# One attention kernel on one core: the first jobs get four PSUM banks and a new order, the direct products end in one VectorE pass, and the stack reads wait for the maxima rows

## What was changed

- The first 14 jobs take four banks in turn: `job_ps`, `o_ps` and the two halves of `pair_ps[2]`. Until step 12 the scores rotate over two of the `pair_ps` buffers instead of three. dq1 joins dq0 and dk0 ahead of step 0, and dk1, q0, k0, q1, k1, v0, v1 come one per step from step 0 on; coh0, coh1, z and zt of the first batch come earlier, fpair and flog later.
- A direct product goes through one ScalarE pass (masked, into a new buffer `dir_part`) and one VectorE pass of 128 partitions, in place of two of 16 partitions.
- A stack read waits for `max_loaded`, that is, until the maxima rows of earlier groups have landed. The loads of `x_raw` for batch 1, of `x_tok` and of `wo` change places in SyncE's order.

```diff
@@ -39,9 +39,11 @@
 JOB_STEPS = {"q0": -20, "k0": -18, "q1": -6, "k1": -4, "v0": -2, "v1": 4, "coh0": 6, "coh1": 10, "z": 11, "zt": 13,
              "max0": 9, "max1": 17, "max2": 25, "max3": 33, "field": 27,
              "tok0": 24, "tok1": 32, "tok2": 40, "tok3": 48, "back0": 34, "back1": 50, "out0": 52, "out1": 54}
-FIRST_STEPS = {"q0": 0, "k0": 1, "dq1": 2, "dk1": 3, "q1": 4, "k1": 5, "cond": 6, "norms": 7, "fpre": 8, "v0": 9,
-               "v1": 11, "fpair": 14, "flog": 15, "coh0": 16, "coh1": 18, "z": 19, "zt": 21}
-BEFORE = ["dq0", "dk0"]
+FIRST_STEPS = {"dk1": 0, "q0": 1, "k0": 2, "q1": 3, "k1": 4, "v0": 5, "v1": 6, "cond": 7, "norms": 7, "fpre": 8,
+               "max0": 9, "coh0": 10, "coh1": 11, "z": 13, "zt": 15, "fpair": 16, "flog": 18}
+BEFORE = ["dq0", "dk0", "dq1"]
+
+EARLY = 14
...
 EVENTS = events()
-SLOT = {event: n % 3 for n, event in enumerate(EVENTS)}
-AHEAD = {event: EVENTS[n - 3] for n, event in enumerate(EVENTS) if n >= 3}
+
+SLOT = {event: n % 2 if n < LEAD else (n - LEAD + 2) % 3 for n, event in enumerate(EVENTS)}
+AHEAD = {event: next((e for e in reversed(EVENTS[:n]) if SLOT[e] == SLOT[event]), None)
+         for n, event in enumerate(EVENTS)}
+
+
+def before_in_bank(job):
+
+    n = PLACE[job]
+    if n < EARLY:
+        return ORDER[n - 4] if n >= 4 else None
+    return ORDER[n - 1] if n > EARLY else last_early(0)
+
+
+def last_early(bank):
+    return ORDER[max(n for n in range(EARLY) if n % 4 == bank)]
+
 
...
+        dir_part = sb("dir_part", [P, 2, S], F32R)
...
-                "dq": (dir_lo_done, 4 * n + 2), "dk": (dir_lo_done, 4 * n + 4),
+                "dq": (dir_lo_done, 2 * n + 1), "dk": (dir_lo_done, 2 * n + 2),
...
             wait(eng, job_filled, PLACE[job] + 1)
 
-        def last_out(job):
-            return job[0].startswith("out") and job[1] == B - 1
+        def bank(job):
+            n = PLACE[job] % 4 if PLACE[job] < EARLY else 0
+            return (job_ps[:, :], o_ps[:, :], pair_ps[2][:, 0, :], pair_ps[2][:, 1, :])[n]
 
...
@@ -272,6 +291,8 @@
                 for side in range(2):
                     sp.wait_ge(side_written[side], 32 * (half + 1))
 
+                wait(sp, max_loaded, 16 * max(2 * half - 2, half))
+
...
@@ -294,18 +315,18 @@
                     sp.dma_start(out.rearrange("b (i p) e -> b p i e", p=P)[b][:, 2 * half:2 * half + 2, :],
                                  y[:, 2 * half:2 * half + 2, :]).then_inc(out_stored, 16)
 
+            load_x(1)
             write_qk(0)
             read_stack(0)
-            load_x(1)
             write_qk(1)
             read_stack(1)
-            load_tokens(0)
-            sp.dma_start(wo[:, :, :], woutT.rearrange("(k p) n -> p k n", p=P)).then_inc(ld_wo, 16)
             for b in range(B):
                 if b + 1 < B:
                     write_qk(2 * b + 2)
                     read_stack(2 * b + 2)
                 if b == 0:
+                    load_tokens(0)
+                    sp.dma_start(wo[:, :, :], woutT.rearrange("(k p) n -> p k n", p=P)).then_inc(ld_wo, 16)
                     sp.wait_ge(fatt_done, 1)
...
@@ -487,9 +508,11 @@
             def direct_high(job):
                 wait_job(act, job)
                 side, pair = "qk".index(job[0][1]), int(job[0][2])
-                m = COL_DIR + 2 * pair + side
-                nc.scalar.activation(stack[:, side, pair, :], job_ps[:, :], ACT.Identity,
-                                     bias=col[:, m:m + 1]).then_inc(dir_hi_done, 1)
+
+                m = COL_PART + 2 * pair + side
+                wait(act, dir_lo_done, 2 * pair + side - 1)
+                nc.scalar.activation(dir_part[:, side, :], bank(job), ACT.Identity, bias=col[:, m:m + 1],
+                                     scale=col[:, COL_MASK + side:COL_MASK + side + 1]).then_inc(dir_hi_done, 1)
 
             def qk_high(job):
...
@@ -622,26 +645,23 @@
                 side, pair = "qk".index(job[0][1]), int(job[0][2])
                 dve.wait_ge(dir_hi_done, 2 * pair + side + 1)
                 m = COL_DIR + 2 * pair + side
-                for a in range(2):
-                    r0 = 64 * a + (2 * HD if side == 0 else 0)
-                    part = stack[r0:r0 + HD, side, pair, :]
-                    nc.vector.scalar_tensor_tensor(out=part, in0=job_ps[r0:r0 + HD, :], scalar=col[r0:r0 + HD, m:m + 1],
-                                                   in1=part.bitcast(F32), op0=ALU.add,
-                                                   op1=ALU.subtract).then_inc(dir_lo_done, 1)
+                nc.vector.scalar_tensor_tensor(out=stack[:, side, pair, :], in0=bank(job), scalar=col[:, m:m + 1],
+                                               in1=dir_part[:, side, :].bitcast(F32), op0=ALU.add,
+                                               op1=ALU.subtract).then_inc(dir_lo_done, 1)
 
             def qk_low(job):
                 name, b = job
...
+            for name in ("dq0", "dk0"):
                 direct_low((name, 0))
             for n in range(LAST_STEP + 2):
                 if n < STEPS:
                     reduce_scores(n)
+                if n == 0:
+                    direct_low(("dq1", 0))
...
@@ -737,8 +759,8 @@
         @block.tensor
         def _(pe):
             def claim(job):
-                if PLACE[job]:
-                    wait(pe, *read_out(ORDER[PLACE[job] - 1]))
+                if before_in_bank(job):
+                    wait(pe, *read_out(before_in_bank(job)))
 
             def split_product(out_ap, stat, mov):
                 for n, (k, a, c) in enumerate(((0, 0, 0), (1, 0, 0), (0, 1, 0), (1, 1, 0), (0, 0, 1), (1, 0, 1))):
...
                     pe.wait_ge(fpairT_done, 1)
                     pe.wait_ge(ld_pe, 16)
-                    nc.tensor.matmul(job_ps[0:B, :], fpairT[:, :], pe_tab[:, :], start=True,
+                    nc.tensor.matmul(bank(job)[0:B, :], fpairT[:, :], pe_tab[:, :], start=True,
                                      stop=True).then_inc(job_filled, 1)
 
             def slot_free(event):
-                if event in AHEAD:
+                if AHEAD[event]:
                     kind, n = AHEAD[event]
                     pe.wait_ge(s_reduced if kind == "S" else exp_done, n + 1)
+                elif SLOT[event] == 2:
+                    for n in (2, 3):
+                        pe.wait_ge(*read_out(last_early(n)))
...
                     if i == 0:
-                        pe.wait_ge(dir_lo_done, 4 * (pair + 1))
+                        pe.wait_ge(dir_lo_done, 2 * (pair + 1))
                 elif u % 16 == 0 or u == 8:
...
                     pe.wait_ge(v_ready, gg + 1)
-                    wait(pe, o_raw_done, gg)
+                    if gg:
+                        pe.wait_ge(o_raw_done, gg)
+                    else:
+                        pe.wait_ge(*read_out(last_early(1)))
...
+
+    low = np.zeros((2, 2, 64), np.float32)
+    low[0, :, 2 * HD:3 * HD] = low[1, :, 0:HD] = 1.0
+    low = low.reshape(2, P)
...
-                           f(L0_cond_be1).reshape(2, P), bdir.reshape(4, P), bc2.reshape(1, P)]).T
+                           f(L0_cond_be1).reshape(2, P), bdir.reshape(4, P), bc2.reshape(1, P),
+                           np.where(low[[0, 1, 0, 1]] > 0, bdir.reshape(4, P), 0.0), low]).T
     arrays = {
```

More of the change, by code:

```diff
@@ L499, in qk_high @@
                 m = COL_BQK + 2 * side + half
-                nc.scalar.activation(qk_hi[:, side, :], job_ps[:, :], ACT.Identity,
+                nc.scalar.activation(qk_hi[:, side, :], bank(job), ACT.Identity,
                                      bias=col[:, m:m + 1]).then_inc(q_hi_done, 1)
@@ L530, in hidden @@
                     wait_job(act, ("z", b - 1))
-                nc.scalar.activation(hT[:, blk, :], job_ps[:, :], ACT.Tanh,
+                nc.scalar.activation(hT[:, blk, :], bank(job), ACT.Tanh,
                                      bias=percond[:, blk, b:b + 1]).then_inc(h_ready, 1)
@@ L540, in logit_exp @@
                     act.wait_ge(pool_step, 8)
-                nc.scalar.activation(ez[:, :], job_ps[:, 0:P], ACT.Exp, scale=-1.0,
+                nc.scalar.activation(ez[:, :], bank(job)[:, 0:P], ACT.Exp, scale=-1.0,
                                      bias=nbc2[:, 0:1]).then_inc(ez_done, 1)
@@ L560, in field_logits @@
                 act.wait_ge(fmax_done, 1)
-                nc.scalar.activation(fexp[:, :], job_ps[0:B, :], ACT.Exp, bias=fstat[:, 5:6],
+                nc.scalar.activation(fexp[:, :], bank(job)[0:B, :], ACT.Exp, bias=fstat[:, 5:6],
                                      accum_out=fstat[:, 6:7]).then_inc(fexp_done, 1)
@@ L581, in evacuate @@
                     wait_job(act, job)
-                    nc.scalar.activation(q_ss[:, :, :].rearrange("p n d -> p (n d)"), job_ps[:, 0:P],
+                    nc.scalar.activation(q_ss[:, :, :].rearrange("p n d -> p (n d)"), bank(job)[:, 0:P],
                                          ACT.Copy).then_inc(norms_done, 1)
@@ L636, in qk_low @@
                 m = COL_BQK + 2 * side + half
```

(28 more changed lines are left out.)

33 lines of the change are left out of this document (16 added, 17 removed).

## The program it belongs to

```python
qkv = (x @ Wqkv.T + bqkv).reshape(Bb, Ss, 3, H, HD).transpose(2, 0, 3, 1, 4)
q, k, v = (qkv[0], qkv[1], qkv[2])
attn = jax.nn.softmax(jnp.einsum('bhid,bhjd->bhij', q, k) / jnp.sqrt(jnp.float32(HD)), axis=-1)
coh = jax.nn.sigmoid(jnp.tanh(comb @ Wc1.T + bc1) @ Wc2.T + bc2).transpose(0, 2, 1)
mod = attn * coh[..., None]
mod = mod / (mod.sum(-1, keepdims=True) + 1e-08)
fp = _layernorm(jax.nn.relu(consciousness_state @ We1.T + be1) @ We2.T + be2, ln_g, ln_b)
fa = jax.nn.softmax(jnp.einsum('be,se->bs', fp, pe), axis=-1)
mod = (1.0 - fi) * mod + fi * fa[:, None, :, None]
out = jnp.einsum('bhij,bhjd->bhid', mod, v).transpose(0, 2, 1, 3).reshape(Bb, Ss, Ee)
return out @ Wout.T + bout
...
x = x + _L0_cond_ref(x, ...)
x = x + _L1_cond_ref(x, ...)     # linear in x: ifft(fft(x) * gate), two quaternion products
```

## Baseline

| | |
|---|---|
| median of 3 runs | 387.99 us (384.2 to 395.54) |
| the profiled execution's own time | 389.38 us |
| its span in the profile | 387.5 us |
| mean granted TensorE clock | 0.863 |
| busy: TensorE, VectorE, ScalarE, GpSimd | 77%, 52%, 46%, 41% |
| chain of waits: TensorE, DMA, VectorE | 59%, 19%, 15% |
| of that DMA, stack<-max_rows | 18% of the span |
| stack<-qk_scratch: 42 transfers of 256 KB, issue to landing | median 9.2 us |

### Its profile

The page is one execution under the profiler, slowest core; times in us unless marked ns, Lnnn a source line. Parts: engine busy times, 40 slices in busy tenths (PEclk is TensorE's granted clock), DMA queues, the critical chain, the costliest instruction groups (busy, mean ns, idle before and its releaser), DMA issues.

```text
span 387.5 us, 4229 instructions
## 1 busy us (share of the span) xinstructions
PE 298.6 (77%) x1559; PEld 141.4 (37%) x1559; DVE 201.1 (52%) x230; ACT 176.6 (46%) x214; POOL 157.9 (41%) x143
## 2 busy tenths in 40 slices
PE   3556677678499759993999299959994798998966
PEld 1221435333234234432444054325441443443324
DVE  5443445236176717580668337755775167786121
ACT  2111111245266527661467266634572367566840
POOL 4800201989999923300098240300790223029400
PEclk9966557579699969995999889998998599998996
DMA  7326359329403940168147900294349200020001
GB/s 241 113 81 111 106 111 116 100 83 138 108 3 121 129 77 3 54 123 96 55 136 136 137 1 3 108 124 68 110 97 121 55 3 0 3 83 2 1 0 54
DMA packets 16019, 31.09 MB, mean 80 GB/s; under 512 B 2232, under 2 KB 8248, under 8 KB 14656
## 3 DMA queue, kind: packets, MB, share of 16 engines
q1 hardware_dynamic: 15168, 30.15, 38.2%
q10 hardware_dynamic: 832, 0.69, 0.7%
HBM read 20.21 MB, written 10.49 MB: 79 GB/s over the span
## 4 chain that ended last, share of the span: by engine, by line
PE 59%; DMA 19%; DVE 15%; issue 3%; ACT 3%; DVEq 0%; ACTq 0%
DMA stack<-max_rows 18%; PE job_ps L745 15%; PE o_ps L944 12%; DVE maxima L618 10%; PE pair_ps L919 10%; PE pair_ps L932 8%; PE job_ps L840 4%; PE job_ps L757 4%; DVE qk_lo L637 3%; PE pair_ps L840 2%; DVE stack L628 2%; DMA x_raw<-xT 1%; PE job_ps L800 1%; PE job_ps L815 1%; ACT stack L491 1%
## 5 line engine op out<-in xcount | busy, mean ns | idle before, releaser
L618 DVE TENSOR_REDUCE maxima<-pair_ps 128x2 f32<-128x1024 f32 x128 | 155.8, 1223 | 135.1 <-PE pair_ps L919 134.9
L479 ACT ACTIVATE probs<-pair_ps 128x1024 f32<-128x1024 f32 x128 | 130.4, 1024 | 111.2 <-PE pair_ps L932 110.5
L932 PE MATMUL pair_ps<-stack 49*128 49x512 f32 x256 | 59.8, 466 | 50.4 <-DMA stack<-max_rows 44.8
L919 PE MATMUL pair_ps<-stack 48*128 48x512 f32 x256 | 69.1, 531 | 4.7 <-DVE stack L628 4.7
L944 PE MATMUL o_ps<-probs,vals 128*32 128x512 f32 x512 | 70.6, 624 | 1.5 <-ACT probs L479 0.8
L932 PEld LDWEIGHTS pair_ps<-stack 49*128 49x128 f32 x256 | 25.7, 199 | 69.4 <-DMA stack<-max_rows 47.8
L358 POOL TENSOR_TENSOR vals<-v_new,row 128x256 f32<-128x256 f32 x16 | 11.4, 730 | 90.5 <-ACT v_new L509 54.2
L919 PEld LDWEIGHTS pair_ps<-stack 48*128 48x128 f32 x256 | 26.5, 200 | 57.0 <-issue 41.4
L456 POOL TENSOR_TENSOR y<-amap,x_tok 128x1024 f32<-128x1024 f32 x4 | 9.5, 2379 | 74.8 <-DMA out<-y 74.7
L456 POOL TENSOR_TENSOR prod<-amap,x_tok 128x1024 f32<-128x1024 f32 x12 | 28.6, 2379 | 0.9
L745 PE MATMUL job_ps<-x_hi,w_hi 128*128 128x512 f32 x48 | 19.9, 500 | 6.2 <-DVE qk_lo L637 4.2
(11 more groups left out here) (108 smaller groups left out, 302.0 us busy)
## 6 DMA issues: line engine op xcount, KB each, us to landing
stack<-qk_scratch SPq DMA_DIRECT2D x42, 256.0 KB, 9.2
qk_scratch<-qk_hi SPq DMA_DIRECT2D x16, 256.0 KB, 2.0
qk_scratch<-qk_lo SPq DMA_DIRECT2D x16, 256.0 KB, 2.0
x_tok<-x SPq DMA_DIRECT2D x4, 512.0 KB, 12.4
out<-y SPq DMA_DIRECT2D x8, 256.0 KB, 2.1
x_raw<-xT SPq DMA_DIRECT2D x3, 512.0 KB, 4.6
fa_now<-fa_rows SPq DMA_DIRECT2D x4, 256.0 KB, 3.7
stack<-qk_scratch SPq DMA_DIRECT2D x6, 128.0 KB, 4.6
```

The costliest lines, as they stand in the source:

```text
L479: nc.scalar.activation(probs[:, t % 4, :, :], ps[:, :, :], ACT.Exp, scale=SCALE).then_inc(exp_done, 1)
L618: nc.vector.tensor_reduce(maxima[:, gg % 2, :, pair, i], pair_ps[SLOT["S", u]][:, :, :], AX_X, ALU.max, negate=True).then_inc(s_reduced, 1)
L919: ins = nc.tensor.matmul(pair_ps[SLOT["S", u]][:, a, :], stack[64 * a:64 * a + ROWS, 0, p, i * P:(i + 1) * P], stack[64 * a:64 * a + ROWS, ...
L932: ins = nc.tensor.matmul(pair_ps[SLOT["T", t]][:, a, :], stack[64 * a:64 * a + ROWS + 1, 1, p, j * P:(j + 1) * P], stack[64 * a:64 * a + R ...
```

## On the chip

New time over old: 0.7905, so faster.

The changed kernel takes 305.81 us (median of 4 runs, 303.91 to 308.48) where the kernel before took 386.98 us beside it. The ratio is 0.7905, with a 95% interval of 0.7814 to 0.7996. A second series gave 306.36 us and 0.7863 (0.7813 to 0.7913). The forecast was 326 us, in 312 to 346. A median is over all runs of a kernel; a ratio leaves out runs that are over 1.5% above the fastest of their kernel.

What follows compares the result with a forecast made beforehand. The prediction took the head's turns on one bank and maxima rows arriving behind stack reads to bound the kernel. Its sum: 388 - 18 (head) - 35 (waits) - 9 (slower clock) = 326 us, between 312 and 346.

Steps and rivals of the forecast that it cites:

- The reads behind the maxima rows: Steady part: maxima rows sent behind 1.5 MB of stack reads leave TensorE idle 39.9 us in six waits; 35 us gained.
- The clock behind the waits: After each of six waits for maxima rows, 12 matmuls run at a slower clock: about 1.5 us per wait, 9 us.
- The head: Up to the first transposed score, engines take turns on one bank; four banks bring it from 70.9 to 58 us.
- coherence work moved: In the head, coh0 and coh1 are done ahead of the first transposed score: 6 us of projections already done.
- Other side: Held reads queue behind one another and token loads, waits return elsewhere, time near 384 us; 0.04 for within 2%.

## Afterwards

### Why the prediction was wrong: right causes, the clock in the head mis-sized

The main cause of the outcome: the change takes away the idle time of TensorE in two places, and with it the lower clock. Idle time fell from 88.9 us (387.5 - 298.6) to 31.0 us (302.1 - 271.1), and the same 1559 matmuls were busy for 271.1 us in place of 298.6. That makes 57.9 + 27.5 = 85.4 us of span. In the median the kernel went from 387.0 to 305.8 us. Of the 27.5 us, 3 lie in the last 16 matmuls, where a second execution of the changed kernel was as slow as the kernel before, so these 3 us are not shown to be the change's doing.

- **The reads behind the maxima rows: right.** I said that 8 KB of maxima rows wait behind 1.5 MB of stack reads, and that letting the reads wait costs nothing. The kernel before with this one line added took 334.1 us, 55 us less, and its waits for maxima rows were gone. With half of the reads issued ahead it took 349.0 us; with the line taken out of the changed kernel, 370.3 us. I counted 35 of the 39.9 us of steady waits as gained; all 39.9 us were.
- **The clock behind the waits: right, somewhat small.** I had 9 us for six waits, from a projection that takes 2.86 us behind a wait and 1.69 us otherwise. With the waits left in place and TensorE kept busy in them, the kernel before gained 12 us behind these six and 3 us behind the first wait, which I had not counted, and took 374.8 us in all.
- **The head: the term that failed.** I summed the work ahead of the first transposed score with the durations of the old head, 3.5 us for a direct product, 2.9 us for a projection, 0.75 us for a score pair, and came to 58 us. It started at 42.7 us. Those durations were the ones of the lower clock (1.2 GHz), which the old head had in most of its time, since TensorE idled about 2 us at each turn: with one bank, the old order and matmuls put into these idle spells, the clock of the head was 0.97, where it was 0.65 without them. Back to back the four direct products took 9.6 us and not 14, and the eight projections 1.7 us each but one (2.87 us), some 15 us and not 23. TensorE was busy for 34.6 us ahead of the mark, where my sum had 52, and the clock of the head rose from 0.73 to 0.88. The old head had even shown the shorter duration, in two of its six projections (1.84 us at 23.89 us, 1.7 us at 64.02 us). I wrote that a busier head could bring the higher clock sooner and left it out. So this term was 15 us too long, the larger part of the 20 us by which the forecast was high. (The sum also had 18 us where its own terms, 13 us in the head and 6 of coherence work moved, make 19.) The rest lies behind the head: from the ninth to the 121st pair the kernel gained 43.4 us, where my terms give 38 as an estimate (five of the six waits, 33.4 us, end inside it; at 35 counted for 39.9 that is 29, and 9 us are the clock). And there are the 3 us of the last matmuls.
- **Banks and order.** Both were needed. In the changed kernel, putting the first jobs back on one bank cost 22 us (327.6 us); putting them back at their old steps, and the load of x for batch 1 behind the first stack read, cost 11 us (316.7 us). Of the order I had counted only 6 us of coherence work moved. The old order also makes the job fpair wait 6.3 us for GpSimd, and the late load makes TensorE wait 5.2 us.
- **The one VectorE pass.** I gave it no term of its own. With it undone alone the kernel took 309.65 us. The first transposed score came 2.4 to 2.8 us later, since VectorE came later to the q and k evictions and the first stack read was issued 2 us later; the rest is within what the changed kernel's own runs show.
- **Other side.** I feared that held reads would queue up and that waits would come back in another place. After the change one wait for a stack read is left, 2.7 us in the head. It did become the limit as soon as the head was made shorter still: with a coherence projection moved three steps up, the first transposed score came 4 us sooner, the read of the second half was 4.05 us late at step 16, and the time was 308.2 us, no better.

On the clock, the Trainium skill, "TensorE: Matmul & The Clock Gate", Part 1, says that "the default state is throttled, and activity releases the throttle". By that rule both the denser head and the missing waits return the clock, and the trace agrees: the granted clock went from 0.863 to 0.966 over the span, and rose to 0.945 when only the waits were filled with work.

With half of the reads ahead the kernel took 15 us more than with none, while TensorE idled only 7.5 us in the waits. In the steady part that is 7.4 us of idle time and 5.5 us of longer matmuls, the same pair of causes. What stays open is what sets the clock in the last 16 matmuls.

### What to carry to other kernels

When a change makes a stretch denser, don't sum the new schedule with the durations of the old one: look at the granted clock of the stretch, take durations from rows at the full level, and count the lower clock behind every idle spell as part of that spell's price. A small transfer that the next stage waits for belongs ahead of the bulk transfers that have slack; one wait on the bulk side was worth 55 us here. Before crediting a few us to a change, look whether one and the same kernel differs by as much from run to run: here the same 16 matmuls took 3.7 or 6.5 us in two executions of one kernel. And ask of each wait removed what the next one is: at the head of this kernel it was the read of the next operands, some 4 us behind.

### What the runs showed of the hardware

- A small transfer issued on ScalarE's queue just behind six reads on SyncE's queue starts late and then is quick. In the kernel before the seven such transfers of maxima rows landed 7 to 12 us after their issue, among them these:

```profile
63.76 7.13 DMA stack<-max_rows
...
90.78 10.90 DMA stack<-max_rows
...
170.24 10.19 DMA stack<-max_rows
...
212.01 11.01 DMA stack<-max_rows
```

  For the group issued at 90.78 us the packets began 8.1 us later after their issue than for the one issued at 112.98 us, which met no reads, and then took 0.5 in place of 0.2 us. The Trainium skill, "DMA: Bandwidth & Descriptors", section "Queues, rings and completion order", says that each DMA engine takes turns, packet by packet, between the queues that have work for it. By that rule a small transfer that has reached the engines should not be held until the reads are through. The trace shows no such turns: of the transfer issued at 90.78 us the first packet began at 100.1 us, when no more than 4 packets of the other queue were still to come. Whether the packets were held in the engines or had not reached them is not shown by a run here.
- The clock does not follow idle time in a simple way. With a coherence projection moved up, and waits of 0.83, 0.76 and 1.74 us in the head, the clock stayed full up to 49 us; in two kernels with the same jobs in the same order it fell soon after a wait of 1.10 and of 1.05 us. In the last 16 matmuls it was full in one execution of the changed kernel (3.69 us) and at the lower level in another (6.53 us). Runs of one and the same kernel had a mean clock between 0.953 and 0.972.
- Writes and reads of the scratch meet as well: with half of the second read put ahead of the maxima rows, that read could be issued only at 35.6 us, where its last write had been issued at 28.0 us. Those writes went out behind the 0.75 MB read of the first half, issued from 23.9 us on. In the kernel before the median write landed in 2 us.
